# Offsets on all partitions, FFN blocks from a normalised half, and the first norm's scale on VectorE

**Profiler page.** The page is one execution under the profiler, slowest core; times in us unless marked ns, Lnnn a source line. Parts: engine busy times, 40 slices in busy tenths (PEclk is TensorE's granted clock), DMA queues, the critical chain, the costliest instruction groups (busy, mean ns, idle before and its releaser), DMA issues.

```text
span 165.2 us, 2930 instructions; the slowest of 8 cores (164.4 to 165.2 us)
## 1 busy us (share of the span) xinstructions
PE 155.1 (94%) x959; PEld 124.7 (75%) x959; DVE 101.3 (61%) x336; ACT 106.7 (65%) x306; POOL 43.2 (26%) x77
## 2 busy tenths in 40 slices
PE   7999999999999999999999999989999998879991
PEld 2479888887888787878888687858788787755670
DVE  0649566673657473773756474967848566879263
ACT  3477489969957487757866597739768571023681
POOL 1016992375926142330014201220000000600000
PEclk9999999999999999999999999999999999999999
DMA  5799999400000000000000000000000000000002
GB/s 134 155 306 325 338 347 346 158 0 4 0 0 2 4 0 0 2 0 4 2 0 0 4 0 0 0 0 4 2 0 2 0 4 0 0 0 0 4 0 64
DMA packets 2691, 9.12 MB, mean 55 GB/s; under 512 B 242, under 2 KB 1651, under 8 KB 2548
## 3 DMA queue, kind: packets, MB, share of 16 engines
q1 hardware_dynamic: 2530, 8.67, 17.0%
q10 hardware_dynamic: 146, 0.27, 0.4%
HBM read 8.67 MB, written 0.26 MB: 54 GB/s over the span
## 4 chain that ended last, share of the span: by engine, by line
PE 55%; issue 22%; DVE 10%; DMA 5%; ACT 3%; POOL 2%; SPq 1%; DVEq 0%; POOLq 0%
PE PS L269 51%; DMA LAYER<-in_layers 5%; PE PS L273 3%; POOL QN L646 1%; DVE IST L1179 1%; ACT E L691 1%; DVE XS L1035 1%; DVE QMX L1005 1%; DVE QD L1010 1%; DVE MM L1030 1%; POOL E L668 1%; SPq L252 1%; DVE XS L1047 1%; ACT LV L691 1%; ACT RS L691 1%
## 5 line engine op out<-in xcount | busy, mean ns | idle before, releaser
L269 PE MATMUL PS<-XS,W1F 128*128 128x256 f32 x96 | 23.4, 383 | 0.7 <-DVE XS L1035 0.7
L269 PE MATMUL PS<-HL,LAYER 128*128 128x256 f32 x96 | 22.0, 379 | 0.0
L269 PEld LDWEIGHTS PS<-XS,W1F 128*128 128x128 f32 x96 | 17.7, 190 | 5.0 <-issue 2.6
L269 PEld LDWEIGHTS PS<-HL,LAYER 128*128 128x128 f32 x96 | 18.1, 190 | 2.6
L269 PE MATMUL PS<-SQ,MEAN 128*128 128x256 f32 x60 | 17.6, 389 | 0.2
L269 PE MATMUL PS<-ZERO 128*128 128x512 bf16 x57 | 16.6, 430 | 1.2 <-DVE ZERO L946 1.2
L691 ACT ACTIVATE SQ<-XS 128x256 f32<-128x256 f32 x26 | 10.7, 415 | 8.4 <-DVE XS L1047 4.8
L691 ACT ACTIVATE LV<-PS,EPSC 128x256 f32<-128x256 f32 x28 | 13.2, 471 | 4.4 <-PE PS L269 4.3
L640 POOL TENSOR_SCALAR XA<-XN,LAYER 128x256 f32<-128x256 f32 x12 | 6.9, 574 | 33.7 <-DVE XN L994 33.7
L269 PE MATMUL PS<-LAYER,XA 128*128 128x128 f32 x96 | 13.6, 285 | 0.2 <-POOL XA L640 0.2
L269 PEld LDWEIGHTS PS<-LAYER,XA 128*128 128x128 f32 x96 | 11.8, 191 | 2.0 <-POOL XA L640 1.7
(11 more groups left out here) (198 smaller groups left out, 342.1 us busy)
## 6 DMA issues: line engine op xcount, KB each, us to landing
LAYER<-in_layers SPq DMA_DIRECT2D x5, 770.0 KB, 14.2
LATE<-in_tail SPq DMA_DIRECT2D x1, 3137.5 KB, 24.2
LAYER<-in_layers SPq DMA_DIRECT2D x1, 576.0 KB, 8.2
XIN<-in_x SPq DMA_DIRECT2D x2, 128.0 KB, 3.5
CONST<-in_early ACTq DMA_DIRECT2D x1, 256.0 KB, 3.5
out<-QE SPq DMA_DIRECT2D x2, 128.0 KB, 2.0
LAYER<-in_layers SPq DMA_DIRECT2D x1, 194.0 KB, 5.2
STATE<-in_ssm SPq DMA_DIRECT2D x1, 128.0 KB
```

The lines of the kernel that those rows point to most:

```text
L269: return nc.tensor.matmul(o, l, r, start=start, stop=stop, skip_group_check=True)
```

**Starting point.**

| | before |
|---|---|
| median of 3 runs | 184.9 us |
| lowest, highest | 167.05, 185.3 us |
| profiled execution, its time | 167.33 us |
| its span (slowest core) | 165.2 us |
| PE busy | 155.1 us, 94% |
| DVE busy | 101.3 us, 61% |
| ACT busy | 106.7 us, 65% |
| POOL busy | 43.2 us, 26% |
| granted TensorE clock in all 8 cores | 0.998 to 1.0 |

**Task.**

```python
for i in range(DEPTH):                      # DEPTH = 6
    xn = _layernorm(x, ln1_w[i], ln1_b[i])
    q, k, v = xn @ wq[i], xn @ wk[i], xn @ wv[i]      # 8 heads of 16
    q, k = softmax(q, axis=-1), softmax(k, axis=-2)
    attn = q @ (k^T @ v)                              # per head
    x = attn @ wo[i] + bo[i] + x
    xn = _layernorm(x, ln2_w[i], ln2_b[i])
    hdn = xn @ w1[i]                                  # 128 -> 512
    hdn = where(hdn >= 0, hdn, 0.01 * hdn)
    x = hdn @ w2[i] + x
...
u_f = rfft(u, n=2 * L)                                # the convolution
y = irfft(u_f * k_f[None], n=2 * L)[..., :L]
```

**Patch.** The output offsets bo are loaded on all 128 partitions, their means taken on VectorE and subtracted on GpSimd, in place of small products on TensorE and copies on ScalarE. VectorE takes over the scale and offset of the first norm. A half XH is normalised once, and the FFN's blocks 2 and 3 are products of it, which ScalarE reads from PSUM; blocks 0 and 1 go as before. The first imaginary sum of the convolution's spectrum moves from GpSimd to VectorE. The orders of the steps change with it on all four engines.

```diff
-        BO = sb("BO", LAYERS * P, rows=1)
+        BO = sb("BO", LAYERS * P)
...
+        RAW = ((0,), (0,))
+        NORMED = sum(len(pairs) < 2 for pairs in RAW)
+
+        def raw(h, f):
+            return f // 2 in RAW[h]
...
-            def offsets_turn():
-                pe.wait_ge(s["bo_in"], 16)
-                for l in range(LAYERS):
-                    last = mm(pPREP[:, l:l + 1], BO[0:1, l * P:(l + 1) * P], ONE[0:1, :])
-                last.then_inc(s["bo_T"], 1)
-
-            def output_bias(l):
-                pe.wait_ge(s["bias_out"], l + 1)
-                pe.wait_ge(s["bo_c"], 1)
-                mm(pPREP[:, P:2 * P], BOT[:, l:l + 1].broadcast_to([P, P]), CENT).then_inc(s["bm_ps"], 1)
...
             # hidden(i, f) on TensorE
-                last = mm(hidden_part(h, f), W1F[l][:, f * P:(f + 1) * P], half(XS, h))
+                if not raw(h, f):
+                    pe.wait_ge(s["xh"], l * NORMED + (h + 1 if NORMED == 2 else 1))
+                last = mm(hidden_part(h, f), W1F[l][:, f * P:(f + 1) * P], half(XS if raw(h, f) else XH, h))
...
             # GpSimd
+            def offset_means():
+                pool.wait_ge(s["bo_sum"], 1)
+                part_done(ts(BOSUM[:, :], BOSUM[:, :], 1.0 / P, 0.0, ALU.mult, ALU.add))
+
+            def output_bias(l):
+                ts(BM[l][:, :], BO[:, l * P:(l + 1) * P], BOSUM[:, l:l + 1], 1.0 / HEADS, ALU.subtract, ALU.mult).then_inc(s["bm_out"], 1)
...
-            def affine(i):
-                l, h = divmod(i, 2)
...
-                pool.wait_ge(s["xn"], i + 1)
-                ts(half(XA, h), half(XN, h), LAYER[l][:, LN:LN + 1], LAYER[l][:, LN + 1:LN + 2], ALU.mult, ALU.add).then_inc(s["xa"], 1)
...
-            def imaginary(g):
-                pool.wait_ge(s["pr"], g + 1)
-                im = blocks(YF[:, SEQ:2 * SEQ], g)
-                tt(im, im, blocks(PR, g), ALU.add).then_inc(s["imaginary"], 1)
...
             # ScalarE
-                act.dma_start(BO[:, :], bo).then_inc(s["bo_in"], 16)
+                act.dma_start(BO[:, :], bo.broadcast_to([P, LAYERS * P])).then_inc(s["bo_in"], 16)
...
-                activation(half(HL[f], h), half(HB[f], h), ACT.Prelu, bias=CB[l][:, f:f + 1], alpha=LEAK).then_inc(s["hl"], 1)
+                activation(half(HL[f], h), half(HB[f], h) if raw(h, f) else hidden_part(h, f), ACT.Prelu, bias=CB[l][:, f:f + 1], alpha=LEAK).then_inc(s["hl"][h], 1)
...
             # VectorE
+            def offset_sums():
+                dve.wait_ge(s["bo_in"], 16)
+                nc.vector.tensor_reduce(BOSUM[:, :], tiles(BO[:, :]), AX.X, ALU.add).then_inc(s["bo_sum"], 1)
...
+            def affine(i):
+                l, h = divmod(i, 2)
+                dve.wait_ge(s["xn"], i + 1)
+                ts(half(XA, h), half(XN, h), LAYER[l][:, LN:LN + 1], LAYER[l][:, LN + 1:LN + 2], ALU.mult, ALU.add).then_inc(s["xa"], 1)
...
+            def normal2(i):
+                h = i % 2
+                dve.wait_ge(s["rs2"], i + 1)
+                tt(half(XH, h), half(XS, h), half(RS[1], h), ALU.mult).then_inc(s["xh"], 1)
...
             # spectra(g)
-                last = tt(re, re, blocks(PI, g), ALU.subtract)
-                if g:
-                    last = tt(im, im, blocks(PR, g), ALU.add)
-                last.then_inc(s["spectra"], 1)
+                tt(re, re, blocks(PI, g), ALU.subtract)
+                tt(im, im, blocks(PR, g), ALU.add).then_inc(s["spectra"], 1)
```

Of the orders, those of VectorE at the start and in layer 3, before and after:

```diff
-            start(); input_stats(0); input_stats(1); input_norm(0); input_norm(1); row_sums(0, 0); row_sums(0, 1)
-            normal1(0); keys_scale(0); normal1(1); keys_scale(1); decay(); queries_max(0); queries_shift(0)
+            start(); input_stats(0); input_stats(1); input_norm(0); input_norm(1); offset_sums(); normal1(0)
+            keys_scale(0); affine(0); keys_scale(1); normal1(1); queries_max(0); affine(1); row_sums(0, 0)
+            row_sums(0, 1); queries_shift(0); queries_max(1); queries_shift(1); queries_sum(0); queries_sum(1)
...
-            scaled(5, 3); residual2(4); residual2(5); normal1(6); keys_scale(6); keys_scale(7); normal1(7)
-            queries_max(6); queries_shift(6); gains(3); queries_max(7); queries_shift(7); queries_sum(6)
+            residual2(5); normal1(6); keys_scale(6); affine(6); keys_scale(7); normal1(7); affine(7); queries_max(6)
+            queries_shift(6); queries_max(7); queries_shift(7); queries_sum(6); gains(3); queries_sum(7); masked(3)
+            merged(3); residual1(6); residual1(7); normal2(6); scaled(6, 0); normal2(7); scaled(6, 1); scaled(7, 0)
+            scaled(7, 1); residual2(6); row_sums(4, 1); residual2(7); normal1(8); keys_scale(8); affine(8)
```

More of the change, by code:

```diff
@@ L234, in build @@
         s["x_in"] = [ctx.enter_context(nc.semaphore(f"x_in{h}")) for h in range(HALVES)]
+        s["h_ps"] = [[ctx.enter_context(nc.semaphore(f"h_ps{h}{pair}")) for pair in range(FB // 2)] for h in range(HALVES)]
+        s["hb"], s["hl"] = ([ctx.enter_context(nc.semaphore(f"{name}{h}")) for h in range(HALVES)] for name in ("hb", "hl"))
         s["attn_in"] = ctx.enter_context(nc.semaphore("attn_in"))
@@ L532, in gated_centre @@
                 last.then_inc(s["gc_ps"], 1)
[L534 to L553, removed]
@@ L554, in _ @@
-            hidden(4, 3); variance2(5); hidden(5, 2); hidden(5, 0); hidden(5, 1); hidden(5, 3); second(4, 0)
-            second(4, 1); second(4, 2); second(4, 3); second(5, 0); second(5, 1); second(5, 2); second(5, 3)
-            variance1(6); keys(6); variance1(7); keys(7); kernel_slices(2); kernel_slices(3); queries(6); values(6)
+            start(); input_turn(0); warm(1); warm(1); input_turn(1); warm(1); warm(1); variance1(0); warm(1)
+            variance1(1); keys(0); keys(1); warm(1); warm(1); warm(1); warm(1); queries(0); hidden_bias_product(0, 0)
@@ new lines, in _ @@
+            hidden_bias_product(0, 1); values(0); weights_turn(0); queries(1); weights_turn(1); values(1)
+            hidden_bias_product(0, 2); warm(1); hidden_bias_product(0, 3); context(0); context(1)
+            hidden_bias_product(1, 0); hidden_bias_product(1, 1); queries_turn(0); merge(0); hidden_bias_product(1, 2)
+            hidden_bias_product(1, 3); queries_turn(1); attend(0); attend(1); hidden(0, 0); variance2(0); hidden(0, 1)
+            variance2(1); hidden(1, 0); hidden(1, 1); hidden(0, 2); hidden(0, 3); second(0, 0); second(0, 1)
@@ new lines, in _ @@
+            hidden(1, 2); second(0, 2); second(0, 3); hidden(1, 3); second(1, 0); second(1, 1); second(1, 2)
+            second(1, 3); variance1(2); keys(2); keys(3); variance1(3); input_centred_turn(0); warm(1); warm(1)
+            input_centred_turn(1); warm(1); warm(1); warm(1); warm(1); values(2); queries(2); weights_turn(2)
+            queries(3); weights_turn(3); values(3); context(2); hidden_bias_product(2, 0); hidden_bias_product(2, 1)
+            context(3); hidden_bias_product(2, 2); hidden_bias_product(2, 3); queries_turn(2); merge(1)
@@ new lines, in _ @@
+            queries_turn(3); attend(2); attend(3); hidden_bias_product(3, 0); hidden(2, 0); variance2(2); hidden(3, 0)
+            variance2(3); hidden(2, 1); hidden(3, 1); hidden(2, 2); hidden(2, 3); second(2, 0); second(2, 1)
+            second(2, 2); second(2, 3); hidden(3, 2); hidden(3, 3); second(3, 0); second(3, 1); second(3, 2)
+            second(3, 3); variance1(4); keys(4); keys(5); variance1(5); warm(2); kernel_slices(0); kernel_slices(1)
+            queries(4); values(4); weights_turn(4); queries(5); values(5); weights_turn(5); hidden_bias_product(3, 1)
@@ new lines, in _ @@
+            hidden_bias_product(3, 2); context(4); context(5); hidden_bias_product(3, 3); queries_turn(4); merge(2)
+            queries_turn(5); attend(4); attend(5); hidden(4, 0); variance2(4); hidden(4, 1); variance2(5)
+            hidden(5, 0); hidden(5, 1); hidden(4, 2); hidden(4, 3); second(4, 0); second(4, 1); hidden(5, 2)
+            hidden(5, 3); second(5, 0); second(4, 2); second(4, 3); second(5, 1); second(5, 2); second(5, 3)
+            variance1(6); keys(6); keys(7); variance1(7); kernel_slices(2); kernel_slices(3); queries(6); values(6)
@@ L562, in _ @@
[L562 to L576, removed]
@@ L582, in _ @@
-            transform(1); stream_turn(0); stream_turn(1); inverse(2); inverse(0); inverse(3); inverse(1)
+            queries_turn(6); merge(3); queries_turn(7); attend(6); attend(7); hidden(6, 0); variance2(6); hidden(7, 0)
+            variance2(7); hidden(6, 1); hidden(7, 1); hidden(6, 2); hidden(6, 3); hidden(7, 2); hidden(7, 3)
+            second(6, 0); second(7, 0); second(6, 1); second(6, 2); second(6, 3); second(7, 1); second(7, 2)
+            second(7, 3); variance1(8); keys(8); keys(9); variance1(9); kernel_slices(4); kernel_slices(5); queries(8)
@@ new lines, in _ @@
+            values(8); weights_turn(8); queries(9); weights_turn(9); values(9); hidden_bias_product(5, 0)
```

(95 more changed lines are left out.)

134 lines of the change are left out of this document (26 added, 108 removed).

**Estimate beforehand.** Bounds: TensorE in the FFN, a chain of waits through the engines in attention. Layers 3.0, start 0.6, end nothing, offset products 0.1: 3.7 us off 167.05 gives 163.3 us; range 160.8 to 166.9 us.

**Effect.** Change in run time: +3.6%.

| | before | changed |
|---|---|---|
| runs | 167.05, 184.9, 185.3, 167.0 us | 172.94, 173.36, 173.15, 172.75 us |
| median | 175.98 us | 173.05 us |
| span of the cores in the profiled execution | 164.4 to 165.2 us | 164.7 to 171.2 us |
| mean granted clock of the cores | 0.998 to 1.0 | 0.98 to 1.0 |

The change makes the kernel slower: the ratio is 1.0361, with a 95% interval of 1.0328 to 1.0394. The two runs of before at about 185 us, and one of 174.0 us in a later repeat of the changed kernel, were disturbed and stand outside the ratios, so the comparison here is of 173 with 167 us.

The account below looks back on a forecast made before the run.

Parts of the forecast that it names:

- sentence on the other side: Slower case: wider load delays first weights 1 us, key exponentials 0.3 us a layer, FFN 0.2; about 171 us; chance 0.10.
- The 0.6 us themselves: At the start, VectorE no longer waits for the layer's weights, which land at 10.4 us: 0.6 us saved.
- The layers: Six layers, each 0.3 us on the second half's query path plus 0.2 us in the FFN: 3.0 us saved.
- The scale and offset on VectorE: Attention part: GpSimd's 0.56 us and a handover of about 0.15 give way to 0.29 on VectorE, saving 0.4 us.
- The second half's path: Attention part, second half's queries: 0.4 us saved, 0.1 taken back by the first half's operation, leaving 0.3 us a layer.
- FFN: VectorE drops four scalings of 0.42 us, adds two normalisations; TensorE's 36 records stay; 0.2 us a layer saved.
- The end: GpSimd's sum of 0.966 us becomes 0.42 on VectorE but pushes the second group's products back 0.4: nothing gained.

**Why the prediction missed.**

The forecast was 163.3 us, faster by 3.7 us; the kernel became slower by 6 us, at 173.05 us against 167.0.

**The main cause** is the load of the output offsets. It grew from 3 KB to 384 KB and kept its place, issued by ScalarE 1.2 us into the kernel, while SyncE's queue was bringing x. The second half of x, which VectorE took up at 5.1 to 6.0 us before, came at 6.2 to 9.9 us, differently on each core. VectorE needs both halves' statistics before it normalises the first, so TensorE stood idle for up to 5.03 us, its granted clock fell to 0.5 (1.2 GHz) until 15 us, its first layer then took 1.1 us longer than on the core with the earliest x, and the slowest of eight cores counts. With this load alone in the kernel before the ratio was 1.027; with the load moved to SyncE's queue behind x and the first weights the changed kernel stood at 0.9986 of before, where the unmoved one had 1.023 in the same series of runs. That the two queues' traffic is served side by side is told by the Trainium skill, "DMA: Bandwidth & Descriptors", section "Queues, rings and completion order": each DMA engine goes round between the queues that have work for it. The traces agree: on ScalarE's queue the load delayed x, behind x on SyncE's it did not.

**The step that failed.** The forecast said that VectorE would no longer wait for the layer's weights at the start, a gain of 0.6 us, "although the offsets on 128 partitions load 128 times the bytes in that stretch". It counted the bytes as nothing. Its sentence on the other side put 1 us on them, and on the first weights. Both missed what the bytes are in front of: x itself, the first thing that anything waits for, and behind it a clock that falls when TensorE idles. The 0.6 us themselves were there once the load stood behind x: with it moved, the first XN started at 10.23 us on the average of the eight cores, against 10.83 before, with the second half of x taken up at 5.48 on the average of both, though that compares executions of two sessions.

**The clock's share.** Between two cores of the changed kernel x came 1.27 us apart (6.40 and 7.67 us) and the first XN 2.7 us apart (10.82 and 13.54); the clock of the one stayed at 1.0, that of the other was 0.66 from 8 to 12 us. With 28 zero products at the start in place of 14, a core whose x came at 9.27 us kept its clock and ended at 168.9 us, where the change had 171.0 with x at 9.20. So about 2 us of a late core's loss are the clock, between executions of two sessions. The Trainium skill, "TensorE: Matmul & The Clock Gate", section "What's actually happening", has it that the slow level is the default and activity releases it; the rows agree in both ways, in the fall after idle time and in the hold under the zeros.

**A third part, in the first layer.** The forecast gave the normalised half XH no price of this kind. XH is formed on VectorE from two tensors in SBUF, and GpSimd reads SBUF for two long operations at the same time. Two cores of one execution, in the kernel with the change whose offsets came from 128 separate rows, show what it costs when they meet. Both had the clock at 1.0 throughout and x at nearly the same time (6.64 and 6.72 us). The first:

```profile
20.54 2.05 POOL L619 TENSOR_TENSOR E<-LA,CONST 128x512 f32<-128x512 f32 x2
...
21.70 1.17 DVE L1026 TENSOR_TENSOR XH<-XS,RS 128x256 f32<-128x256 f32 x1
...
30.36 0.42 DVE L974 TENSOR_TENSOR XN<-XS,RS 128x256 f32<-128x256 f32 x1 [0.51 <-ACT RS L675]
```

and the second:

```profile
20.73 2.31 POOL L619 TENSOR_TENSOR E<-LA,CONST 128x512 f32<-128x512 f32 x2
...
21.71 0.43 DVE L1026 TENSOR_TENSOR XH<-XS,RS 128x256 f32<-128x256 f32 x1 [0.88 <-ACT RS L675]
...
29.50 0.43 DVE L974 TENSOR_TENSOR XN<-XS,RS 128x256 f32<-128x256 f32 x1 [0.51 <-ACT RS L675]
```

The first core's two XH took 1.17 and 1.29 us, the second's 0.43 and 0.60; the layer took 19.30 and 18.35 us from first XN to first XN, and the spans were 166.1 and 165.3 us. In the changed kernel the XH took 1.17 and 1.29 us on all six cores whose x came after 7.6 us, the slowest among them, and 0.42 and 0.61 on the other two. On the slowest core TensorE stood idle for 0.57 us for the first of them. So of the 6.5 us by which the slowest core of the changed kernel ended behind the one with the earliest x, about 1 us is neither x nor the clock. This is read from traces; no run moved the GpSimd operations.

**The layers: 3.0 us forecast, next to nothing measured.** On the core of the changed kernel whose x came earliest and whose clock stayed at 1.0, five layers took 91.21 us; before it was 91.20 on the core compared, and 91.19 to 91.60 on all eight. The fourth and fifth layer were 0.15 us shorter each, the second and third 0.18 and 0.12 us longer. Term by term:

- The scale and offset on VectorE was taken at 0.288 us, from a tensor_scalar with constants. With two scalars per partition it took 0.409. The nearer row stood on the same engine, the normalisation of x: the same form over 128 columns took 0.344 us. The way from XN to the products got shorter by 0.16 us, not by 0.4.
- The second half's path did not end earlier. In the fifth layer the first half's residual started at 91.31 us against 91.58, but the second's at 92.08 against about 92.01. TensorE's products for it ended at 91.88 us against 91.98, but in VectorE's order a copy of KTM now stands between the two residuals, from 91.76 to 92.04 us.
- FFN: 0.2 us a layer were forecast and 8.06 us measured against 8.02. The forecast had read rightly that TensorE is the limit, and then still took something off it. A record takes 0.21 us (54 of them took 11.34 us in one stretch of the chain before), so 36 are 7.6 us, and no work of VectorE or ScalarE changes that.
- GpSimd's new order cost some of it. In the third layer an XN of 0.42 us took 1.12, on all eight cores. Timeline of the same core of the changed kernel:

```profile
43.23 4.82 POOL L627 TENSOR_TENSOR E<-E,CDM 128x1024 f32<-128x1024 f32 x2
...
47.21 1.12 DVE L974 TENSOR_TENSOR XN<-XS,RS 128x256 f32<-128x256 f32 x1 [0.51 <-ACT RS L675]
```

  GpSimd's two operations end at 48.05 us and the XN at 48.33, 0.28 us later, so most of its time went by while they ran. Before, the same two ran from 38.69 to 43.59 us, beside VectorE operations that read PSUM, and the XN took 0.42. The Trainium skill, "SBUF — State Buffer", section "Who interferes with whom", says that a VectorE instruction with two inputs in SBUF contends with a GpSimd instruction that reads SBUF. The trace agrees, with 0.42 against 1.12 us. The half-wise normalisation of the FFN is of the same kind: XH, from two tensors in SBUF, took 0.450 us on average, while the scalings from PSUM that it replaces took 0.416. TensorE waited for the same two operations too (0.49 us, until 48.10). The third layer took 18.60 us against 18.48; that the order is what it lost is read from the trace, and no run undid it.

**The end.** Nothing was forecast and nothing came: from the start of the last residual of the layers to the end it was 45.73 us on that core, before 45.85 on the core compared, with the imaginary sum at 0.418 us on VectorE in place of 0.97 on GpSimd.

**What stays open.** In the first comparison the change cost 3.6%, in the later ones 2.3%. In the later ones the kernel before had a mean clock of 0.98 to 0.99 in all runs and took 1.6 us longer, while the change took the same 173 us. From 20 to 40 us the change had there a granted clock of 0.96 to 1.00 on its eight cores, and the kernel with the load moved 0.86 to 0.93: in the latter it was 0.81 from about 26 us, up to 32 on one core and up to 41 on another. Why the clock falls there in the one and hardly in the other was not found. With the load moved, the first XN starts 0.6 us earlier and the kernel gains 0.2 us; where the other 0.4 go was not followed.

**What to carry to other kernels.**

Before a load at the start gets wider, look at what lands first and who waits for it: a load on another queue can hold it back, here by up to 4.7 us. Put loads that are needed late behind those that are needed first, on the same queue, and read the landing time on every core, since the slowest counts and the second half of x came up to 3.7 us apart on the cores. Work that moves from PSUM inputs to two SBUF inputs on VectorE should be laid beside GpSimd's long operations on the timeline first, and an engine that a stage is bound by gains nothing from work taken off the others.

**What the runs showed of the hardware.**

- With the same 384 KB beside it, the second half of x was taken up at 6.16 us on one core and at 9.88 on another of the same execution (before 5.80 and 5.17 on these two), and which core suffers changes from run to run. The kernel before had its spans within 0.8 us.
- A VectorE operation on two SBUF inputs took 0.43 us on a core where it started 0.98 us behind the start of two GpSimd operations that read SBUF, and 1.17 us on a core of the same execution where it started 1.16 us behind; the layer took 0.95 us longer there.
- 128 reads of one row of HBM cost no more than could be measured against 128 different rows (ratios 1.0228 and 1.0239, each within 0.5%).
- In the later runs the granted clock was below 1.0 between 20 and 40 us although TensorE was busy all along: 0.93 over a stretch with 19.76 of 20 us busy, on a core of the kernel with the load moved, and 0.81 in its part from 26 to 32 us. The kernel before took 168.6 us in these runs and 167.0 in the first ones.
